# One column of ones per head in V's operand, in place of sixteen

### Which function is being tuned?

```python
attn = jnp.einsum('bhnd,bhsd->bhns', q, k) * SCALE
attn = jax.nn.softmax(attn, axis=-1)
o = jnp.einsum('bhns,bhsd->bhnd', attn, v)
```

### What was edited?

The stationary operand of a head has 17 columns, 16 of V and one of ones; the tiles of V are packed accordingly. The matmul writes rows 0 to 16 of each head's 32 rows of `o_acc`. Rows 17 to 31, which the transpose still reads, are set to zero once by VectorE in the prologue, and the first PV waits for that.

```diff
-        v_one = {"F": [sb("v_self", [P, TT, H, 2 * HD])], "G": [sb(f"v_ctx{i}", [P, H, 2 * HD]) for i in range(3)]}
+        v_one = {"F": [sb("v_self", [P, TT, H, HD + 1])], "G": [sb(f"v_ctx{i}", [P, H, HD + 1]) for i in range(3)]}
...
-                nc.gpsimd.memset(t[:, :, :, HD:2 * HD].rearrange("p t h d -> p (t h) d"), 1.0).then_inc(const_ready, 1)
+                nc.gpsimd.memset(t[:, :, :, HD:HD + 1].rearrange("p t h d -> p (t h) d"), 1.0).then_inc(const_ready, 1)
...
-                nc.gpsimd.memset(t[:, :, HD:2 * HD], 1.0).then_inc(const_ready, 1)
+                nc.gpsimd.memset(t[:, :, HD:HD + 1], 1.0).then_inc(const_ready, 1)
...
+            nc.vector.memset(o_acc[:, :], 0.0).then_inc(acc_zero, 1)
...
-                        if in_acc:
+                        if not in_acc:
+                            pe.wait_ge(acc_zero, 1)
+                        else:
...
-                            last = mm(o_acc[32 * j:32 * (j + 1), i * NT:(i + 1) * NT], v_head,
+                            last = mm(o_acc[32 * j:32 * j + HD + 1, i * NT:(i + 1) * NT], v_head,
```

More of the change, by code:

```diff
@@ L336, in build_program @@
         sel_ready = semaphore("sel_ready")
+        acc_zero = semaphore("acc_zero")
         silu_exp = semaphore("silu_exp")
```

### What did one profiled run look like?

One profiled execution on the slowest core, in us unless ns is written; L12 is line 12 of the kernel. 1 busy time (PEld: TensorE's weight loads), 2 busy tenths in 40 slices (PEclk: granted clock), 3 DMA queues, 4 the chain that ended last, 5 costly groups with the idle time before them and its releaser, 6 DMA issues.

```text
span 2825.5 us, 64163 instructions
## 1 busy us (share of the span) xinstructions
PE 2711.5 (96%) x27518; PEld 2010.7 (71%) x27518; DVE 1773.9 (63%) x3287; ACT 1177.4 (42%) x1537; POOL 452.2 (16%) x461
## 2 busy tenths in 40 slices
PE   6899999999999999999999999999999999999997
PEld 5566777777777777776777777777777777777776
DVE  3556677666666676666566666656666666666652
ACT  0234444444444444444344444444444444444442
POOL 0111111211111111111111111111111111111111
PEclk7889999999999999999999999999999999999999
DMA  4200000000000100010000000010010000000000
GB/s 146 69 27 16 16 16 16 16 18 16 16 13 11 35 7 27 31 37 11 11 20 11 13 17 11 9 33 29 29 35 23 19 15 27 14 20 21 15 16 16
DMA packets 43963, 66.83 MB, mean 24 GB/s; under 512 B 4018, under 2 KB 27508, under 8 KB 43684
## 3 DMA queue, kind: packets, MB, share of 16 engines
q1 hardware_dynamic: 43684, 62.74, 7.0%
HBM read 58.34 MB, written 4.39 MB: 22 GB/s over the span
## 4 chain that ended last, share of the span: by engine, by line
PE 76%; DVE 15%; ACT 5%; issue 3%; POOL 0%; DMA 0%; SPq 0%; POOLq 0%; DVEq 0%; ACTq 0%
PE score L1062 12%; PE ring L1121 12%; PE ring L1000 10%; DVE row_max_F L752 8%; PE score L1033 8%; PE o_acc L1090 7%; PE ring L1102 7%; PE ring L1112 6%; ACT probs_F L882 5%; DVE row_max_G L752 4%; PE score L1042 3%; PE score L1067 3%; PE ring L901 2%; PE ring L1016 2%; PE ring L1019 1%
## 5 line engine op out<-in xcount | busy, mean ns | idle before, releaser
L752 DVE TENSOR_REDUCE row_max_F<-score 128x8 f32<-128x2048 f32 x192 | 439.9, 2291 | 183.2 <-PE score L1033 183.2
L882 ACT ACTIVATE probs_F<-score 128x2048 f32<-128x2048 f32 x192 | 360.4, 1877 | 190.0 <-PE score L1067 190.0
L882 ACT ACTIVATE probs_G<-score 120x2048 f32<-120x2048 f32 x128 | 240.3, 1877 | 364.0 <-PE score L1067 364.0
L1112 PE MATMUL ring<-x_t_E,w_fc 128*128 128x256 f32 x1536 | 377.7, 390 | 3.2 <-ACT x_t_E L840 3.2
L1121 PE MATMUL ring<-w_fc,h_t 128*128 128x256 f32 x1536 | 358.9, 387 | 1.0 <-ACT h_t L892 1.0
L1112 PEld LDWEIGHTS ring<-x_t_E,w_fc 128*128 128x128 f32 x1536 | 278.0, 190 | 79.1 <-issue 48.6
L1121 PEld LDWEIGHTS ring<-w_fc,h_t 128*128 128x128 f32 x1536 | 288.3, 192 | 45.7 <-ACT h_t L892 1.4
L892 ACT ACTIVATE h_t<-ring,cols 128x256 f32<-128x256 f32 x384 | 160.9, 470 | 375.4 <-PE ring L1112 373.4
L752 DVE TENSOR_REDUCE row_max_G<-score 128x16 f32<-128x1920 f32 x128 | 275.4, 2152 | 18.9 <-PE score L1042 18.9
L1062 PE MATMUL score<-q_F,k_F 32*128 32x256 f32 x3072 | 242.5, 400 | 28.6 <-ACT probs_F L882 27.6
L1033 PE MATMUL score<-k_F,q_F 32*128 32x256 f32 x3072 | 226.7, 410 | 19.9 <-DVE row_max_F L752 8.9
(11 more groups left out here) (134 smaller groups left out, 3839.5 us busy)
## 6 DMA issues: line engine op xcount, KB each, us to landing
gate_now_P<-gate_rows SPq DMA_DIRECT2D x48, 256.0 KB, 3.4
gate_now_E<-gate_rows SPq DMA_DIRECT2D x48, 256.0 KB, 3.7
x<-in_x_dram SPq DMA_DIRECT2D x16, 256.0 KB, 4.6
out_dram<-x SPq DMA_DIRECT2D x16, 256.0 KB, 2.2
context<-in_ctx_dram SPq DMA_DIRECT2D x32, 120.0 KB, 3.3
room<-in_ctx_dram SPq DMA_DIRECT2D x32, 120.0 KB, 2.4
w_fc<-in_L_xcond_fc_w_dram SPq DMA_DIRECT2D x2, 1024.0 KB, 11.8
w_fc<-in_L_xcond_mlp_w_dram SPq DMA_DIRECT2D x2, 1024.0 KB, 5.6
```

The lines of the kernel that those rows point to most:

```text
L752: nc.vector.tensor_reduce(dst, src, AX.X, ALU.max).then_inc(row_max_ready[r].sem, 1)
L882: nc.scalar.activation(probs[r][v % 2][0:keys, :, :], score[0:keys, :].rearrange("p (h q) -> p h q", h=2 * GROUPS), ACT.Exp, scale=SCALE). ...
L1112: last = mm(ps[:, c % 2 * NT:(c % 2 + 1) * NT], w_fc1[:, k, c * P:(c + 1) * P], x_t[r][:, k, :], start=k == 0, stop=k == KC - 1)
```

### What were the times without the change?

| | before |
|---|---|
| median of 3 runs | 2828.93 us (2828.63 to 2830.22) |
| the profiled execution | 2827.29 us, span 2825.5 us |
| TensorE matmul (PE) busy | 2711.5 us, 96% |
| TensorE weight load (PEld) busy | 2010.7 us, 71% |
| VectorE (DVE) busy | 1773.9 us, 63% |
| ScalarE (ACT) busy | 1177.4 us, 42% |
| GpSimd (POOL) busy | 452.2 us, 16% |
| mean granted clock of TensorE | 0.985 of full speed |

### Did it help?

About level: a run takes 0.14% less time than it did.

The kernel after the change takes 2824.48 us (median of 20 runs, 2823.18 to 2826.39), the kernel before 2828.64 us (20 runs, 2827.07 to 2830.71). The ratio is 0.9986 with a 95% interval of 0.9979 to 0.9992: 4.2 us less, clear of noise, and inside the 0.2% that was forecast as the likeliest band. The profiled execution after has a span of 2822.3 us, 3.2 us less than the one before.

A forecast was written before the change was run, and what follows sets the result against it. The prediction took TensorE's matmul side to bound PV, with nearly all load time hidden. Uncovered first loads counted 1 us of at most 4 us and prologue work nothing: about -1 us, put at 2827.5 us, range 2819 to 2832 us.

The forecast's parts named there:

- the likeliest band: Whole kernel: time within 0.2% of the kernel before, chance 0.67.
- TensorE's matmul side bounds a PV, and nearly all the load time lies under matmuls: PV stretch: matmuls busy all 1.00 us, loads 0.42 us; some 60 us of load time removed, nearly all covered.
- Fifteen columns are 12 ns of a load, and only the first load of a PV can be bare, at most 4 us: PV's weight loads: 12 ns less each; at most the first of each of 320 PV counts, 4 us.
- Most PV follow directly on another step's matmuls, so 1 us of the 4 is taken: First load of each PV: mostly directly behind another step's matmuls, so 1 us taken of 4 us.
- No other term stands in the sum: Whole kernel: the sum is about -1 us, from the first loads of PV alone.
- GpSimd's and VectorE's prologue work counts nothing: Prologue: shorter memsets and zeroing, under 1 us, fall where VectorE waits for other things; counted as nothing.
- The faster side: PV's four rounds: half of 22 ns each shrinks with the columns, 6 to 7 us, 2822 us; faster by over 0.2%: 0.24.
- The slower side: PV's loads: 17 columns at 68-byte stride as slow as 128, 38 us more, 2867 us; slower by over 0.2%: 0.09.

The follow-up runs named there:

- one column: Against the kernel after: each head's operand is its column of ones alone, product with V left out, accumulator set to 1 once; 2818.17 us, ratio 0.9967 to before.

### Why the prediction came out as it did

The kernel takes 4.2 us less than before, and the main cause is the shorter load of the first four operands of each PV, the attention step that multiplies probabilities by V. It gives about 2 us directly, and another 1.6 us in the profiled runs goes with a fall of TensorE's clock that the kernel before has in mid-run and the kernel after hasn't. With 32 columns a head the first round of four matmuls took 240 ns, with 17 it takes 228 ns, and the second and third take 216 ns in both. With 17 columns for the first four heads alone the kernel took 2823.79 us (0.9983 of before, 0.9974 to 0.9992); with 17 columns for the last four alone 2828.27 us (0.9999, 0.999 to 1.0008).

- *TensorE's matmul side bounds a PV, and nearly all the load time lies under matmuls.* It held: some 60 us of loads were taken away, counted one by one (they overlap; the time in which any of them runs fell by 16 us), and the time fell by 4.2 us, and the narrow loads of the last four heads bought nothing.
- *Fifteen columns are 12 ns of a load, and only the first load of a PV can be bare, at most 4 us.* Both numbers held: a load went from 109 to 97 ns, the first round from 240 to 228 ns, and PV's matmuls are 4.0 us less busy in sum. That the whole gain, 4.2 us, lies so near to this bound is luck: 1.6 us of it came with the clock, which the bound doesn't hold.
- *Most PV follow directly on other matmuls, so 1 us of the 4 is taken.* This term was mis-sized. Directly behind other matmuls is not covered: every one of the 314 PV that can be timed shows the extra. A load is not brought forward where the array goes over from one tile shape to another, and 317 of the 320 PV follow a step in another shape, nearly always the scores in their 32-row tiles (the other three follow a PV, but after almost 1 us of idle, and show the extra too). With each PV issued twice the second set, behind matmuls of its own shape, started with a round of 216 ns, though its load had a wait in front. In place of 1 us the start times of the same instructions in the two traces draw apart evenly by about 2 us from 251 to 2701 us. It isn't 4, since some PV are off the path that sets the time, as the chain of waits shows: it holds 211 of the 320 PV in both kernels, 201 of them between these times, which at 12 ns are 2.4 us.
- *No other term stands in the sum.* That missed the clock. In the profiled run of the kernel before, TensorE's clock fell to 1.2 GHz once near 1400 us, in that of the kernel after it didn't, and 1.6 us of the difference arise there. It fell in the traces of all three timed kernels whose first round was 240 ns (before, the zeroing alone, the last four heads narrow) and in none of the three with a shorter one (after, the first four narrow, one column). The time of all runs goes the same way: the two kernels at 228 ns are 4.2 and 4.6 us faster in the median, about 2 us more than the even part, and the two others at 240 ns are like the kernel before. So the fall goes with the longer first round; how is open. TensorE waits 2.5 us for VectorE's maximum at this place in every one of the six traces, with the fall and without. The mean granted clock of single runs is a coarser sign: 0.986 or more in 18 of the 20 runs of the kernel after, whose other two, at 0.985, are its slowest (2826.25 and 2826.39 us), and 0.985 in 20 of 27 runs of the kernel before, but in only 4 of 11 with the last four heads narrow.
- *GpSimd's and VectorE's prologue work counts nothing.* It held as far as the runs can tell: with the zeroing alone the kernel took 2828.18 us (ratio 1.0, 0.9991 to 1.0009, which is 2.5 us to either side).
- *The faster side, all four rounds shrinking by 6 to 7 us.* It didn't come: the second and third round stayed at 216 ns and the fourth at 329 ns up to the next step. The 22 ns by which a quarter of a PV (0.25 us) exceeds a full-width record (0.228 us) were no cost of every round: both are means over a step, 216 ns a round or record, and the rest is paid once, where the tile shape changes.
- *The slower side, loads of 17 columns at a 68-byte stride losing their rate.* It didn't come: they take 97 ns.

The forecast of 2827.5 us was 3 us too high: about 1 us by the term of the first loads and 1.6 us by the clock. It was also 0.4 us lower than its own sum, since 1 us off the measured 2828.93 us is 2827.9 us. That the time still lies well inside the range and the likeliest band owes something to their width: 0.2% is 5.7 us, more than the whole effect.

The 2 us and the 1.6 us make 3.6 of the 4.2 us. The other half microsecond is less than what the first 250 us move from trace to trace (the kernel with the zeroing alone stood 2.7 us behind the kernel before there, the one with the last four heads narrow 0.4 us ahead), and isn't traced to a cause.

### What carries over to other kernels?

Weight-load time that lies under running matmuls is worth nothing however much of it is cut; look instead for the first load behind a change of the array's tile shape, which no neighbouring step covers, and compare the first record of a step with its median (403 against 379 ns here). The columns hold only a small part of what the change of shape costs: a PV took 1.00 us between steps of other shapes and 0.86 us behind its own, and narrowing its operand gave back 0.012 of the 0.14 us; a full-width step behind scores took 0.19 us more than behind its own kind (1.92 against 1.73 us for 8 records). So the order of the steps, which puts a PV between scores and full-width steps, holds more than the width of an operand; no run here tried another order. And when a change is this small, compare start times of the same instruction in both traces: an even drift and a jump are two causes.

### What did the runs show of the hardware?

- A load of a stationary float32 operand took 83 ns for one column, 97 ns for 17, 109 ns for 32 and 189 ns for 128.
- Behind a step of another tile shape the first round of four column tiles took 240 ns at 32 columns, 228 at 17 and 215 at one; directly behind its own shape, at 32 columns, 216 ns. The loads of the former started 2 ns ahead of their matmuls, those of the latter 214 ns. From the last round to a next step of another shape it was 329 ns, to one of its own shape 216 ns. A semaphore wait in front of the load, when it was already met, cost nothing.
- TensorE's clock fell to 1.2 GHz in the middle of a run that kept it busy for 96% of the span, just behind a wait of 2.52 us, and cost 1.6 us. A step shorter by 12 ns went with its absence, behind a wait of 2.53 us. The page TensorE: Matmul & The Clock Gate of the Trainium skill, section Part 1: The HAM clock gate, says that the clock gate follows how busy the array has been; the trace of the kernel before agrees in that the fall came behind a stretch in which the array waited, but that doesn't tell it from the kernel after, which waited as long and had no fall.
